# Setup moved behind the first tiles, and a new order for the last ones, in a fused attention and routed-FFN kernel

## The diff under test

At the start, the sums of the biases are done while VectorE waits for the router's weights; the centred router weights are written to PSUM and not to SBUF; the work on Wout, the order mask and the token numbers comes in step 2, behind VectorE's share of the second tile. Of the first three tiles VectorE takes 10, 8 and 6 heads (it was 6 each). At the end, the batch before the last gets its load scaled, turned and its first hidden units one step earlier, and from step 64 on TensorE's list has at most one hidden unit ahead of a tile's sums (`hidden_ahead`), with all other units behind them; ScalarE's list has a tile's residual, score row and squares ahead of the stores, norms and activations. The last two batches are turned through the banks of the projections (`psT`), and for the last batch it is done two steps earlier, while its gate (an exponential) comes after its hidden units. The rows of the batch two before the last are normed and put out a step earlier.

```diff
         tiles, hidden, rows = list(range(TB)), list(range(FT)), list(range(KS))
-        usual = {"route": r + 1, "scatter": slots(tiles, r + 1, 2), "load": r + 4, "apply": r + 5, "turn": r + 6,
-                 "hidden": slots(hidden, r + 6, 2), "rows": slots(rows, r + 10, 1), "norm": {r + 13: rows[0:2], r + 15: rows[2:4]},
-                 "put": slots(rows, r + 13, 1)}
+        usual = {"route": r + 1, "scatter": slots(tiles, r + 1, 2), "load": r + 4, "apply": r + 5, "gate": r + 5, "turn": r + 6,
+                 "hidden": slots(hidden, r + 6, 2), "rows": slots(rows, r + 10, 1),
+                 "norm": {r + 13: rows[0:2], r + 15: rows[2:4]}, "put": slots(rows, r + 13, 1)}
         if b == B - 3:
             usual["rows"] = {r + 10: [0], r + 11: [1, 2], r + 12: [3]}
-            usual["norm"], usual["put"] = {r + 14: rows}, {r + 15: rows}
+            usual["norm"] = usual["put"] = {r + 13: rows[0:3], r + 14: rows[3:4]}
         if b == B - 2:
             usual["scatter"] = slots(tiles, r + 1, 3)
-            usual["load"], usual["apply"], usual["turn"] = r + 3, r + 4, r + 5
-            usual["hidden"] = {r + 5: hidden[0:3], r + 6: hidden[3:5], r + 7: hidden[5:6], r + 8: hidden[6:8]}
+            usual["load"], usual["apply"], usual["gate"], usual["turn"] = r + 3, r + 3, r + 3, r + 4
+            usual["hidden"] = {r + 4: hidden[0:2], r + 5: hidden[2:3], r + 6: hidden[3:5], r + 7: hidden[5:6],
+                               r + 8: hidden[6:8]}
             usual["rows"] = slots(rows, r + 9, 1)
             usual["norm"] = usual["put"] = slots(rows, r + 10, 1)
         if b == B - 1:
-            usual["scatter"], usual["load"], usual["apply"], usual["turn"] = {r + 1: tiles}, r + 1, r + 3, r + 5
-            usual["hidden"], usual["rows"] = {r + 5: hidden}, slots(rows, r + 6, 1)
+            usual["scatter"], usual["load"], usual["apply"], usual["turn"] = {r + 1: tiles}, r + 1, r + 2, r + 3
+            usual["hidden"], usual["gate"], usual["rows"] = {r + 5: hidden}, r + 5, slots(rows, r + 6, 1)
             usual["norm"] = usual["put"] = slots(rows, r + 7, 1)
         return usual
...
+    def hidden_ahead(i):
+        if i < NT:
+            return len(due("hidden", i))
+        return 1 if plans[B - 2]["turn"] == i else 0
     LASTS = max(i for p in plans for i in p["put"]) + 1
     def pool_heads(i):
         if i < 4:
-            return H - 6
+            return (H, H - 10, H - 8, H - 6)[i]
         moves = len(due("scatter", i)) + len(due("put", i))
         return H - max(0, min(moves, 4) - 1) - len(due_batch("route", i))
...
+        def psT(b, a):
+            return {B - 2: [psKV, psF0], B - 1: [psQ, psKV]}.get(b, psF)[a]
         not_before = psD[:, 0:P]
         probs = psD[:, P:P + H * H]
         row_inv = psD[:, 384:400]
         gate_sum = psD[:, 400:404]
-        q_share = psD[:, 404:500]
         var_offset = psD[:, 500:502]
+        own_index, own_number = psD[:, 502:503], psD[:, 503:504]
+        router_half = psD[:, 0:D]
+        def q_share(i):
+            return psD[:, 256:416] if i < 3 else psD[:, 404:500]
         down_loaded, bdown_loaded, bias_loaded = sem("down_loaded"), sem("bdown_loaded"), sem("bias_loaded")
...
             def turn(i):
                 for b in due_batch("turn", i):
-                    wait(pe, plus_ready, b * KS)
+                    if b >= B - 2:
+                        pe.wait_ge(q_copied, NT)
+                        pe.wait_ge(kv_copied, NT)
+                    if b == B - 1:
+                        pe.wait_ge(row_copied, NT)
+                    else:
+                        wait(pe, plus_ready, b * KS - (1 if b == B - 2 else 0))
                     for s in range(KS):
                         pe.wait_ge(y_ready, b * KS + s + 1)
                         for a in range(KD):
-                            mm = pe.transpose(psF[a][:, s * P:(s + 1) * P], chosen_x[:, b % 2, s, a * P:(a + 1) * P],
+                            mm = pe.transpose(psT(b, a)[:, s * P:(s + 1) * P], chosen_x[:, b % 2, s, a * P:(a + 1) * P],
                                               ident[:])
                             if s == KS - 1:
                                 mm.then_inc(chosenT_made, 1)
-            def form_hidden(i):
-                for b, f in due("hidden", i):
+            def form_hidden(units):
+                for b, f in units:
                     n = b * FT + f
                     if n == 0:
                         pe.wait_ge(rest_loaded, 48)
                     wait(pe, hid_ready, n - 1)
                     if f < 2:
                         pe.wait_ge(chosenT_copied, KD * (b + 1))
+                        wait(pe, plus_ready, b * KS - 1 + f)
                     for a in range(KD):
                         mm = pe.matmul(psF[f % 2][:], w1_sb[:, a, f * P:(f + 1) * P], chosenT[:, a, :],
                                        start=(a == 0), stop=(a == KD - 1))
@@ -404,9 +431,11 @@
                 T = tile(i, 0)
                 if T is not None:
                     project(T)
-                turn(i)
+                units = due("hidden", i)
+                if i < NT:
+                    turn(i)
                 if hidden_early(i):
-                    form_hidden(i)
+                    form_hidden(units)
                 form_rows(i)
                 if row_early(i):
                     turn_score(i)
@@ -431,11 +460,18 @@
                         mm = pe.matmul(psR[:, j:j + 1], beats[:, T % 2, j * P:(j + 1) * P], ones_col[:],
                                        start=False, stop=(n == TB - 1), skip_group_check=True)
                     mm.then_inc(summed, 1)
-                if not hidden_early(i):
-                    form_hidden(i)
+                ahead = hidden_ahead(i)
+                if ahead and not hidden_early(i):
+                    if i >= NT:
+                        turn(i)
+                    form_hidden(units[:ahead])
                 T = tile(i, 3)
                 if T is not None:
                     sum_values(T)
+                if i >= NT:
+                    if not ahead:
+                        turn(i)
+                    form_hidden(units[ahead:])
...
+            def copy_chosen(i):
                 for b in due_batch("turn", i):
                     wait(act, hid_made, b * FT)
                     for a in range(KD):
                         act.wait_ge(chosenT_made, KD * b + a + 1)
-                        nc.scalar.activation(chosenT[:, a, :], psF[a][:], ACT.Copy, scale=0.5
+                        nc.scalar.activation(chosenT[:, a, :], psT(b, a)[:], ACT.Copy, scale=0.5
                                              ).then_inc(chosenT_copied, 1)
...
+            for i in range(LASTS):
                 T = tile(i, 2)
-                if T is not None:
-                    exponents(T, H - HALF if tile(i, 4) is not None else 0, H)
+                halfway = HALF if T is not None and i >= 4 else 0
+                copy_sums(i)
+                if i < NT:
+                    copy_projections(i)
+                    copy_chosen(i)
+                    dense_rows(i)
+                    chosen_rows(i)
+                    if row_early(i):
+                        copy_row(i)
+                    if hidden_early(i):
+                        activate_hidden(i)
+                    if halfway:
+                        exponents(T, 0, halfway)
+                    copy_residual(i)
+                    if not row_early(i):
+                        copy_row(i)
+                    copy_values(i)
+                    square_rows(i)
+                    if T is not None:
+                        exponents(T, halfway, H)
+                else:
+                    copy_residual(i)
+                    copy_row(i)
+                    square_rows(i)
+                    if T is not None:
+                        copy_chosen(i)
+                        exponents(T, 0, H)
+                    dense_rows(i)
+                    chosen_rows(i)
+                    if T is None:
+                        copy_chosen(i)
                 if i == 2:
                     act.wait_ge(router_step, 6)
...
                         nc.scalar.activation(chosen[:, 0:D], chosen[:, 0:D], ACT.Copy, scale=chosen[:, YSCALE:YSCALE + 1]
                                              ).then_inc(y_ready, 1)
+                for b in due_batch("gate", i):
                     wait(act, gate_summed, b)
...
-            def prepare():
-                dve.wait_ge(wout_loaded, 16)
-
-
-                dve.tensor_scalar(router_sb[:], router_sb[:], router_mean[:], None, ALU.subtract
-                                  ).then_inc(router_step, 1)
...
+            def form_gate(b):
+                dve.wait_ge(gate_exped, b + 1)
+                dve.tensor_scalar(gate_sum, gate_exp[:], 1.0, None, ALU.add).then_inc(gate_summed, 1)
+                dve.wait_ge(gate_summed, b + 1)
+                wait(dve, plus_ready, KS * b)
```

(85 more changed lines are left out.)

## The computation

```python
q, k, v = split_heads(x @ Wq + bq, (x @ Wdown + bdown) @ Wup + bup)   # 16 heads of 16
att = softmax(einsum('bthd,btgd->bthg', q, k) / sqrt(16))              # 16 x 16 for each token
x = layernorm(x + einsum('bthg,btgd->bthd', att, v).reshape(B, T, D) @ Wout + bout)
idx = top_k(x @ w_router, 512)                                         # per batch of 1,024
h = gelu(x[idx] @ W1 + b1)                                             # 256 -> 1024
x = layernorm(x.at[idx].add(sigmoid(score[idx]) * (h @ W2 + b2)))
```

## Where the time went without the edit

| | |
|---|---|
| time, median of 3 runs | 875.14 us (875.07 to 875.25) |
| time of the profiled execution | 874.41 us |
| span of its profile | 872.6 us |
| VectorE (DVE) busy | 762.2 us, 87% |
| TensorE (PE) busy | 750.6 us, 86% |
| GpSimd (POOL) busy | 697.0 us, 80% |
| ScalarE (ACT) busy | 621.9 us, 71% |
| granted clock of TensorE, 820 to 840 us / 840 to 873 us | 0.91 / 0.83 |
| VectorE's share of the first tile's products | from 25.70 us, 1.76 us for 6 heads |
| a hidden unit of the FFN on TensorE, mid-kernel clock | 1.72 to 1.86 us |
| VectorE, first to fourth row block of the batch before the last | done at 812.1, 815.7, 819.2, 822.8 us |

### Profiler output for the unedited kernel

One profiled execution on the slowest core, in us unless ns is written; L12 is line 12 of the kernel. 1 busy time (PEld: TensorE's weight loads), 2 busy tenths in 40 slices (PEclk: granted clock), 3 DMA queues, 4 the chain that ended last, 5 costly groups with the idle time before them and its releaser, 6 DMA issues. The chain is left out here.

```text
span 872.6 us, 14801 instructions
## 1 busy us (share of the span) xinstructions
PE 750.6 (86%) x4363; PEld 585.4 (67%) x4363; DVE 762.2 (87%) x863; ACT 621.9 (71%) x2908; POOL 697.0 (80%) x359
## 2 busy tenths in 40 slices
PE   7477877676999999998999899989999899989793
PEld 4266766575767776777667776777677766775653
DVE  7999999999999999999999999999999999992100
ACT  2478877667787788868987688868887788675331
POOL 4368888888878899889988899989988998933612
PEclk9799889979999999999999999999999999989997
DMA  2300000101000111101111101110101101011100
GB/s 66 119 13 25 25 26 24 37 21 55 25 24 33 56 37 31 44 26 56 38 37 37 56 26 40 35 62 31 37 31 34 59 31 35 22 37 39 65 13 24
DMA packets 30328, 33.43 MB, mean 38 GB/s; under 512 B 4850, under 2 KB 27488, under 8 KB 30248
## 3 DMA queue, kind: packets, MB, share of 16 engines
q1 hardware_dynamic: 24874, 23.22, 8.4%
q0 software_dynamic: 4608, 8.48, 2.8%
q10 hardware_dynamic: 766, 0.79, 0.3%
HBM read 15.61 MB, written 21.10 MB: 42 GB/s over the span
## 5 line engine op out<-in xcount | busy, mean ns | idle before, releaser
L660 POOL TENSOR_TENSOR qk_prod<-q_sb,kv_sb 128x4096 f32<-128x4096 f32 (+3 forms) x64 | 510.8, 7982 | 23.9 <-ACT kv_sb L542 15.3
L393 PE MATMUL psO<-ident,pv_prod 128*128 128x128 f32 x2048 | 264.6, 288 | 74.6 <-DVE pv_prod L774 74.3
L476 ACT ACTIVATE expo<-logits,neg_max 128x16 f32<-128x16 f32 x1024 | 299.4, 297 | 38.1 <-DVE neg_max L757 37.8
L393 PEld LDWEIGHTS psO<-ident,pv_prod 128*128 128x128 f32 x2048 | 242.4, 149 | 102.6 <-issue 83.2
L774 DVE TENSOR_TENSOR pv_prod<-psD,kv_sb 128x2048 f32<-128x2048 f32 x128 | 287.2, 2285 | 2.2
L754 DVE TENSOR_REDUCE logits<-qk_prod 128x256 f32<-128x4096 f32 x64 | 282.5, 4414 | 6.8 <-issue 6.2
L476 ACT ACTIVATION_READ_ACCUMULATOR expo<-logits,neg_max 128x1 f32 x1024 | 195.2, 191 | 0.0
L370 PE MATMUL psF<-chosenT,w_sb 128*128 128x512 f32 x256 | 117.6, 604 | 2.9 <-ACT chosenT L503 2.9
L383 PE MATMUL psF<-w_sb,hidT 128*128 128x256 f32 x512 | 115.4, 379 | 0.0
L383 PEld LDWEIGHTS psF<-w_sb,hidT 128*128 128x128 f32 x512 | 94.8, 190 | 14.9
L611 POOL TENSOR_TENSOR row_sb<-var,minus_half 128x2 f32<-128x2 f32 x64 | 46.0, 719 | 70.1 <-DVE var L827 69.7
(11 more groups left out here) (110 smaller groups left out, 858.4 us busy)
## 6 DMA issues: line engine op xcount, KB each, us to landing
xT_sb<-xT SPq DMA_DIRECT2D x64, 128.0 KB, 2.1
out<-out_sb SPq DMA_DIRECT2D x64, 128.0 KB, 2.0
chosen_x<-chosen_dram SPq DMA_DIRECT2D x32, 130.0 KB, 2.5
w_sb<-W SPq DMA_DIRECT2D x2, 1024.0 KB, 6.3
chosen_dram<-row_sb,route POOLq DMA_INDIRECT x64, 2.3
out<-plus_sb,target POOLq DMA_INDIRECT x32, 2.5
wq_sb<-Wq ACTq DMA_DIRECT2D x1, 257.0 KB, 3.2
wout_sb<-Wout ACTq DMA_DIRECT2D x1, 256.0 KB, 4.7
```

The lines of the kernel that those rows point to most:

```text
L393: mm = pe.matmul(psO[:, a * P:(a + 1) * P], pv_prod[:, g * D + a * P:g * D + (a + 1) * P], ident[:], start=(g == 0 and a == 0), stop=(g == ...
L476: e = nc.scalar.activation(expo[:, u, h * H:(h + 1) * H], logits[:, u, h * H:(h + 1) * H], ACT.Exp, bias=neg_max[:, u, h:h + 1], accum_out ...
L660: pool.tensor_tensor(products(T, 0, hp), heads(q_sb[:, T % QR, 0:hp * DH], 0, hp), keys(T, 0, hp), ALU.mult).then_inc(qk_pool, 1)
```

## On the chip

The kernel now needs 1.6% less time.

The new kernel takes 861.15 us (860.95 to 861.77), beside 875.19 us for the kernel before on the same chip: a ratio of 0.984, 95% interval 0.983 to 0.985, 14.0 us less. The profiled span is 859.2 us instead of 872.6.

What follows compares the result with a forecast made beforehand. VectorE was taken to bound the kernel up to the last tile, then the last batch's chain and TensorE; 875.1 - 9.3 (start) - 10.7 (end) = 855.1 us, 855.5 with new waits, range 850.5 to 861.5 us.

Steps and rivals of the forecast that it cites:

- VectorE sets the pace, so an earlier start is kept: Up to the last tile: VectorE, busy 289.5 of 300 us, sets the pace; beginning its steps earlier moves everything behind it.
- The start, 9.3 us: VectorE's setup, long beside GpSimd's multiplication, gets shorter: second tile's logits at about 25.3 us instead of 34.57, 9.3 us earlier.
- The start's gain is kept to the end of VectorE's stage: From the second tile's logits on: the 9.3 us lead stays whole to the end of VectorE's stage.
- The end, 10.7 us: After about 787 us, last batch's chain and TensorE: last hidden units at about 817.5 us, 10.7 us earlier.
- a little lost to new waits: Allowance in the sum for new waits, turning 855.1 us into 855.5.
- 4.7 us of sums: Last tile's sums, no longer behind three hidden units, start at about 787 us instead of 791.71.
- about 2 of puts: Near the first scatter: puts of an earlier batch no longer hold the route, about 2 us.
- a gap of 3.4 us: TensorE's idle gap at 774 us, 3.4 us long, is filled.
- The first scatter was to come some 8 us earlier: Last batch's chain: earlier last sums and puts off the route bring the first scatter some 8 us before 808.04.
- TensorE was to gain as much: TensorE at the end gains as much as the scatter chain, by its filled gap (3.4 us) and last turn (5.6 us).
- The turn of the last batch, 5.6 us: Last batch's turn no longer waits for row blocks, norms and the gate's table load: 5.6 us between rows and 828.24.
- The strongest way to the other side: Setup still collides with GpSimd (3.5 us or more each), reordered lists stall ScalarE and TensorE: 877 us; chance of slower 0.02.

## Review

### Why the prediction was right in its direction and its range, and wrong in the end's share

The new kernel takes 861.15 us; 855.5 us was forecast, with a range of 850.5 to 861.5 us. The forecast gain was 19.6 us, the measured one 14.0. The time lies 0.35 us inside the range, and the slowest of the four runs, 861.77 us, lies outside; that the range holds is in part luck. The main cause of the gain is VectorE's earlier start: the start's half of the change alone brought 10.1 us (865.3 beside 875.41 us), the end's half alone 5.3 us (870.14 us). The prediction had it the other way round, 9.3 us for the start and 10.7 for the end.

**VectorE sets the pace, so an earlier start is kept: right.** With only the start changed, the second tile's logits came 9.9 us and the last tile's 9.3 us earlier, over some 735 us of unchanged work.

**The start, 9.3 us: right, and its mechanism shown.** The step was that VectorE's setup was long because one small operation ran beside GpSimd's multiplication. In the profile before there were two: one took 6.19 us and one 5.03 us, where the same ones took 0.95 and 0.42 us in the new kernel. The size came out all the same, since it was added up from the new kernel's side: the first logits were expected near 15 us and the second at 25.3, and began at 15.01 and 24.72. The two differences, 5.2 + 4.6 us, are as much as the 9.85 us by which the second logits came earlier, but only because the rest cancels: the cutting of the biases begins 1.9 us earlier (7.78 instead of 9.70 us), and against that stand 1.06 + 0.53 us more for VectorE's larger shares of the first two tiles and a wait of 0.38 us. The second of these holds is shown by a pair of kernels, both with the rest of the setup ahead of the first step: with one operand of the products with Wout in PSUM the kernel took 860.47 us and the operation 0.42; with that operand in SBUF 863.17 us, and the operation 3.54, until GpSimd's multiplication was over. The first one, the bias operation, is read from the profiles alone: in the new kernel it ends at 10.9 us, ahead of GpSimd's first multiplication at 11.57. Setup behind the first tiles brings nothing more once the operand is in PSUM (860.47 us with it ahead, 861.15 with it behind): VectorE is busy from 11.4 us on in either order. What the ten heads brought was not tried alone. The Trainium skill (SBUF — State Buffer, "Who interferes with whom") says that a VectorE instruction with two SBUF inputs and a GpSimd instruction that reads SBUF exclude each other, and that the later one is blocked until the earlier is done; the 3.54 us beside GpSimd's 3.40 us agree, and so does the kernel before with 5.03 us beside 5.48.

**The start's gain is kept to the end of VectorE's stage: nearly.** In the profile of the new kernel 1.0 of 9.5 us went between tile 18 and tile 19, after a stretch in which TensorE's mean granted clock was 0.84 instead of 0.95, levels of 1.2 and 2.4 GHz mixed. Of seven profiles of kernels with the new start or a variant of it, three lost 1.0 to 1.2 us at that place and four at most 0.2. In the three, TensorE's sums of one tile ahead of it took 6.1 to 6.3 us, in the four 5.0 to 5.4. One of the four is the kernel whose last turn alone was put a step later, whose lists are those of the new kernel up to there. So this loss belongs to the execution and not to the change. In this profile it is about one of the 5.6 us that are missing.

**The end, 10.7 us: this step failed.** Counted from the last tile's logits, the last hidden units start 5.3 us earlier. The term that was mis-sized is the one for waits that the new order of the lists makes: the sum allowed 0.4 us for them ("a little lost to new waits"), and between the start of the last sums and the last score alone they took 3.0 us. Nor do the parts that the prediction names add up to its figures: 4.7 us of sums and about 2 of puts are 6.7 and not 8, and 3.4 us of a gap and 5.6 at the turn are 9.0 and not 10.7. Two steps behind the figure were wrong.

- The first scatter was to come some 8 us earlier: it came 4.6 us earlier. The last sums did start 4.9 us earlier (4.7 were forecast), and with the puts gone from ahead of the route the stretch from the last score to the first scatter was 2.7 us shorter (about 2 were forecast). But of the 4.9 us only 1.9 were left at the last score. The prediction took two hindrances out of the chain, the units ahead of the last sums and the puts ahead of the route, and did not see that both came back elsewhere in the new lists. The last sums were done at 782.1 us, but ScalarE copied them at 784.4, behind the activation of a hidden unit. GpSimd was in three puts until 785.1 us and only then made the score of tile 62, whose row ScalarE takes ahead of the last tile's squares; the last score followed at 790.8. These waits lie side by side. With that hidden unit moved behind the last sums the copy came at 782.6, but tile 62's score was no earlier (786.8 us beside 786.4), held by the puts; the kernel took 864.8 us, since three units then stood ahead of the last score. With the puts also back where they had been, tile 62's score came at 783.6, the three units still stood ahead of the last one, and the kernel took 861.95 us.
- TensorE was to gain as much, by filling a gap of 3.4 us and at the last turn. Up to the first row block of the batch before the last it gained 2.2 us, and all of that by a higher granted clock (1.00 instead of 0.91): it was idle for 4.9 us there, and for 5.0 before, so as much idle time came back elsewhere as was filled. The fourth row block came 0.4 us later, since it waits for the last batch's turn. That wait is no loss, though: with the turn behind the row block, TensorE ran its row blocks without a gap, the last hidden units started 1.35 us later, counted from the last logits, and the kernel took 861.59 us. The scatters, load, turn and copies on one side and the units and row blocks on the other end together, so that the gain of either one alone is not kept.

**The turn of the last batch, 5.6 us: right.** The step was that the turn no longer waits behind row blocks, norms and the gate's table load. From the start of the fourth row block to the units it is 3.5 us instead of 9.1: 5.6 us. Counted along TensorE's list, this term less the row block's 0.4 us is the end's 5.3. Counted along the last batch's chain, 4.6 of the 5.3 us are the earlier scatter and 0.7 lie behind it. Both are needed, since the turn, now ahead of that row block, waits for the loads; neither was tried alone.

**The strongest way to the other side** (collisions with GpSimd remain, the new lists stall both engines, 877 us): waits of the new lists were there, 3.0 us on the way to the last score, but no operation of VectorE's setup was held any more.

### What to carry to other kernels

When an engine's small operations look long, see what another engine ran beside them: moving one operand to PSUM, and another operation to a moment when the other engine is idle, gave back ten microseconds here. When work is taken from ahead of a critical piece in one engine's list, walk the new lists of all engines through that piece before counting the gain, since the next wait is often side by side with the one removed, as ScalarE's activation and GpSimd's puts were. Where two chains meet, as the loads and the row blocks did here, a gain on one of them alone is not kept.

### What the runs showed of the hardware

- VectorE's product of two SBUF operands (0.41 us when not held) took 3.54 and 5.03 us beside GpSimd multiplications of 3.40 and 5.48 us; with one operand in PSUM it took 0.42 us beside one of 3.42. In the kernel before, the first product of a pair, recorded from 18.56 us, was not held (0.41 us), although GpSimd's multiplication is recorded from 18.28; only the second, from 19.01, was. So the recorded start on GpSimd does not say to 0.3 us when the hold begins.
- A short idle time of TensorE could cost more than itself, by the granted clock behind it. Three hidden units took 6.71 us at a mean granted clock of 0.80 after 2.65 us of waiting, and 5.60 us at 1.00 in the kernel without that wait. A row block took 5.05 us at 0.70 after a turn with waits of 0.5 and 1.0 us; in the new kernel, whose turn had waits of 0.2 to 0.4 us, it took 3.62 us at 1.00. The length of the idle time does not decide it by itself: behind the 1.46 us of waiting in the new kernel the hidden units ran at 1.00.
- Seven profiles of kernels with the new start or a variant of it came past the first FFN units in two groups: four lost at most 0.2 us of their lead there, three lost 1.0 to 1.2 us. The four runs of the new kernel differ by nearly as much (860.95 to 861.77 us).
